# Four-step denominator sums in the last query chunk, additions placed by the attention's planner, eight probability buffers

## The chip, the cores and the metric

The kernel runs on one core of a Trainium2 chip. Its engines are TensorE (PE, with its weight loads as PEld), VectorE (DVE), ScalarE (ACT), GpSimd (POOL) and SyncE (SP), which here only issues DMAs. The metric is the device time of one execution in microseconds, less is better.

## The reference

Two layers work on two images of 256 channels and 56 x 56 = 3136 tokens: a windowed attention without softmax, then a causal attention over all tokens of an image, then a mixture of experts. The change touches the causal attention alone, in 8 heads of 32 channels:

```python
att = jnp.einsum('bhqd,bhkd->bhqk', q, k) * (1.0 / math.sqrt(HD))
att = jnp.where(causal[None, None], att, jnp.float32(-jnp.inf))
att = jax.nn.softmax(att, axis=-1)
y = jnp.einsum('bhqk,bhkd->bhqd', att, v)
```

## The kernel before

The two images run one after the other through the same code. In each, the attention makes two passes, c = 0 and c = 1, over four heads each. A pass goes through 13 chunks of queries, s = 0 to 12: twelve of 256 queries and a last one of 64. A chunk goes through its keys in steps j. A step is a tile of 128 keys, in the last chunk two tiles.

- `st` (L1317, with the causal mask L1323): PE computes scores with the keys on the partitions, into one of two PSUM banks, and ACT writes their exponential (L1227) into `probs`, a ring of `STEPS` = 6 buffers, one for a step. A step of a full chunk has two `st` parts of two heads.
- `pv` (L1336): PE multiplies a step's probabilities with the values.
- `den`: PE multiplies with `ones` for the softmax denominators. POOL first adds the probabilities of two steps (L1181) into `pairs`, a ring of `PAIRS` = 3, and PE works on the sum (L1348). The last steps of a chunk go in unsummed (L1355). An f32 matmul is two records in the trace.
- `max`, `widest`, `row`: waves of matmuls (L1286, mask L1291), whose row maxima DVE takes from PSUM (L1239, L1240, L1247). They are due some chunks ahead, since the maxima travel to the queries as a shift (L1298, L1205, a DMA).
- `out`, `invert`, `spread`, `finish`: the end of a chunk. ACT copies the two sums out of PSUM (L1212); a DMA lays the denominators on 128 partitions (L1162), DVE inverts them (L1257), one DMA writes them out (L1165) and another reads them back over the heads' lanes (L1169), and POOL multiplies (L1190, `wide<-sums`). The chunk of 64 queries needs no DMA: DVE inverts its denominators where they lie.

`attention_order` is a planner in Python. It keeps a modelled time for each engine, takes the next unit of PE's work by readiness and rank, and writes one list `order`. Every engine then works through its own part of that list in order, with semaphores between them. POOL has no entry of its own for an addition in the list: it takes an addition where the `den` that needs it stands. ACT may overwrite a buffer of `probs` once the step's `pv` and its reader, the addition or the unsummed `den`, are through.

## Time and profile before

| | |
|---|---|
| median of 3 runs | 2454.22 us (2453.38 to 2457.1) |
| profiled execution, its own time | 2455.51 us |
| its span in the trace | 2453.7 us |
| attention in the span, first image | 377 to 875 us |
| attention in the span, second image | about 1308 to 1807 us |
| busy in the whole span | PE 91%, DVE 68%, ACT 48%, POOL 42% |

The share of PE counts matmuls whose ends are modelled, so a gap in it means that PE stood, but the absence of one doesn't mean that it ran at its peak. The shares are means over stages that differ: in the attention four engines are busy at once. The code is the same for both images, and their attentions lie about 932 us apart.

### The profile page before, as it was taken

To read this page: it belongs to the slowest core of one execution; us is meant where nothing else is said; L and a number is where in the kernel's file an instruction comes from. 1 tells how busy PE (TensorE), PEld (TensorE's weight loads), DVE (VectorE), ACT (ScalarE), POOL (GpSimd) and SP (SyncE) were. 2 spreads that over 40 slices of the span, in tenths; PEclk is the share of its full clock that TensorE was granted. 3 is DMA by queue.
4 is the path that set the end of the run, shared out by engine and by line. 5 is a ranking of instruction groups with operands and counts; after the bars stand their busy time and mean duration, and the time that the engine had idled before them with its cause. 6 is when DMAs were issued, how large, how long until landed. Compare 5 with 4: busy or idle time off the path is not lost. (4 is left out here: it accounts for less than half of the span.)

```text
span 2453.7 us, 70415 instructions
## 1 busy us (share of the span) xinstructions
PE 2231.2 (91%) x30569; PEld 1304.4 (53%) x30569; DVE 1669.6 (68%) x2554; ACT 1183.9 (48%) x2106; POOL 1029.7 (42%) x624
## 2 busy tenths in 40 slices
PE   3998988999999985998997999999985899999999
PEld 2555654555555564554753555555564455555554
DVE  4766777998799444766677998799636655555554
ACT  1010125777777831110124777777842555555554
POOL 1856003777577862657002777577863000000000
PEclk9999998999999996999998999999996899999999
DMA  5001244110100054001234210110045413223130
GB/s 134 1 1 53 68 158 125 38 27 22 32 22 14 9 169 121 1 1 54 68 119 133 65 30 22 26 25 17 8 139 182 110 64 106 74 85 106 54 98 16
DMA packets 157960, 159.39 MB, mean 65 GB/s; under 512 B 46590, under 2 KB 153862, under 8 KB 156134
## 3 DMA queue, kind: packets, MB, share of 16 engines
q1 hardware_dynamic: 145984, 145.07, 20.2%
q10 hardware_dynamic: 11658, 9.74, 1.4%
q8 instruction: 242, 3.96, 0.7%
q14 instruction: 76, 0.62, 0.1%
HBM read 108.91 MB, written 45.65 MB: 63 GB/s over the span
## 5 line engine op out<-in xcount | busy, mean ns | idle before, releaser
L1227 ACT ACTIVATE probs<-banks 128x512 f32<-128x512 f32 (+1 forms) x1300 | 707.3, 580 | 183.5 <-PE banks L1317 117.9
L1181 POOL TENSOR_TENSOR pairs<-probs 128x1024 f32<-128x1024 f32 (+1 forms) x288 | 654.6, 2281 | 256.5 <-ACT probs L1227 206.2
L1239 DVE TENSOR_REDUCE top<-banks 128x3 f32<-128x1536 f32 (+5 forms) x364 | 576.4, 1583 | 132.3 <-PE banks L1286 64.5
L1317 PE MATMUL banks<-q_terms,k_terms 97*32 97x256 f16 (+1 forms) x10384 | 471.9, 268 | 13.1 <-issue 5.7
L1336 PE MATMUL banks<-probs,values 128*32 128x256 f32 (+2 forms) x5792 | 399.7, 352 | 4.2 <-ACT sums L1212 2.6
L1317 PEld LDWEIGHTS banks<-q_terms,k_terms 97*32 97x32 f16 x10384 | 233.8, 95 | 221.2 <-ACT probs L1227 108.6
L418 POOL TENSOR_TENSOR scores<-biased,nmask 112x1008 f32<-112x1008 f32 x112 | 234.2, 2105 | 167.9 <-DVE biased L514 112.3
L1842 PE MATMUL banks<-xs,w_sb 128*128 128x448 f16 x1344 | 274.7, 355 | 7.2 <-DVE xs L1770 5.3
L1864 PE MATMUL banks<-hid,w_sb 128*128 128x448 f16 x1344 | 272.4, 353 | 0.0
L1240 DVE TENSOR_REDUCE top<-banks 128x1 f32<-128x512 f32 (+5 forms) x364 | 226.4, 622 | 0.0
L1782 DVE SCALAR_TENSOR_TENSOR weighed<-gel,up_h,comb_b 128x896 f32<-128x896 f32 x112 | 129.0, 1152 | 142.9 <-ACT gel L1677 142.5
L1677 ACT ACTIVATE gel<-banks,b_sb,down_h 128x448 f32<-128x448 f32 x224 | 161.5, 723 | 110.7 <-PE banks L1842 110.6
L1842 PEld LDWEIGHTS banks<-xs,w_sb 128*128 128x128 f16 x1344 | 132.0, 98 | 131.7 <-DVE xs L1770 5.4
L1864 PEld LDWEIGHTS banks<-hid,w_sb 128*128 128x128 f16 x1344 | 130.4, 98 | 129.3 <-issue 8.5
L1790 DVE TENSOR_TENSOR hid<-weighed,hid 128x896 f16<-128x896 f32 x112 | 122.2, 1091 | 100.6 <-ACT hid L1682 100.6
L1348 PE MATMUL banks<-pairs,ones 128*32 128x256 f32 (+1 forms) x2496 | 178.1, 355 | 8.9 <-POOL pairs L1181 6.8
L1336 PEld LDWEIGHTS banks<-probs,values 128*32 128x32 f32 x5792 | 164.0, 110 | 24.3 <-ACT sums L1212 8.9
L1682 ACT ACTIVATE hid<-weighed 128x896 f16<-128x896 f32 x112 | 106.4, 950 | 137.3 <-DVE weighed L1782 137.3
L1286 PE MATMUL banks<-base 32*128 32x512 f16 (+4 forms) x1456 | 137.1, 367 | 22.0 <-PEq L697 14.8
L511 DVE TENSOR_TENSOR biased<-banks,strip 112x784 f32<-112x784 f32 x112 | 109.1, 974 | 50.1 <-PE banks L629 46.8
L453 ACT ACTIVATE wide<-summed 128x2500 f32<-128x2500 f32 x4 | 9.5, 2386 | 277.0 <-DVE summed L545 277.0
L629 PE MATMUL banks<-q_strip,keys 64*112 64x252 f32 x896 | 133.6, 416 | 0.0
(182 smaller groups left out, 2518.5 us busy)
## 6 DMA issues: line engine op xcount, KB each, us to landing
comb_b<-comb_rows SPq DMA_DIRECT2D x14, 1792.0 KB
base<-in_x SPq DMA_DIRECT2D x6, 1568.0 KB, 14.4
q_terms<-parts SPq DMA_DIRECT2D x144, 64.0 KB
keys<-in_x SPq DMA_DIRECT2D x4, 1568.0 KB, 8.7
stream_rows<-tiles SPq DMA_DIRECT2D x2, 3136.0 KB, 14.9
parts<-split SPq DMA_DIRECT2D x56, 112.0 KB, 2.9
v_rows<-v_tile SPq DMA_DIRECT2D x56, 112.0 KB, 2.8
tiles_again<-stream_rows SPq DMA_DIRECT2D x14, 448.0 KB, 9.1
```

The source lines that it names most:

```text
L418: pool.tensor_tensor(scores[0:PT, n % LAG, :].rearrange("p (h w) -> p h w", h=HC), biased[0:PT, n % 2, :].rearrange("p (h w) -> p h w", h=HC),
L1181: pool.tensor_tensor(pairs[:, n % PAIRS, :, 0:w], probs[:, step % STEPS, :, 0:w], probs[:, (step + 1) % STEPS, :, 0:w], ALU.add).then_inc( ...
L1227: act.activation(probs[0:keys, step % STEPS, h:h + heads, at:w], scores_at(ps[ST[slot[u] % len(ST)]], s, j, heads), ACT.Exp, scale=rate).t ...
L1239: dve.tensor_reduce(top[0:rows, r % 2, 0:HC - 1, kb], banks[0:rows, TRIO:TRIO + HC - 1, 0:w], AX.X, ALU.max).then_inc(max_done, 1)
L1240: dve.tensor_reduce(top[0:rows, r % 2, HC - 1:HC, kb], banks[0:rows, spare:spare + 1, 0:w], AX.X, ALU.max).then_inc(max_done, 1)
L1286: mm = pe.matmul(wave_banks[h][0:rows, 0:w], q_hi[lanes, c, 128 * i:128 * i + rows], k_hi[lanes, c, a:a + w], start=True, stop=not last, s ...
L1317: mm = pe.matmul(bank[lane:lane + span, col + at:col + w], k_terms[c][:, h + k, 128 * tile + lane:128 * tile + lane + span], q_terms[:, b, ...
L1336: mm = pe.matmul(ps[SUMS][32 * h:32 * h + 32, at:w], values[0:keys, tile, col:col + 32], probs[0:keys, step % STEPS, h, t * w + at:t * w + w],
L1348: mm = pe.matmul(ps[SUMS][32 * h:32 * h + 32, QC:QC + w], ones[:], pairs[:, pair_no[u] % PAIRS, h, t * w:t * w + w], start=False, stop=Fal ...
L1677: act.activation(gel[:, turn % 2, c, :], ps[HID[n % 4]][:, 0:SUP], ACT.Gelu, bias=b1_sb[:, turn % EXPERTS, c:c + 1], scale=down_h[:, 0:1]) ...
L1842: mm = pe.matmul(ps[HID[n % 4]][:, 0:SUP], w1_sb[:, a, e, k, c * 128:(c + 1) * 128], xs[:, g % 2, b, k, :], start=(k + a + b == 0), stop=( ...
L1864: mm = pe.matmul(ps[OUTS[c]][:, 0:SUP], w2_sb[:, a, e, k, c * 128:(c + 1) * 128], hid[:, turn % 3, b, k, :], start=False, stop=(e == EXPER ...
```

## The change

The order gets entries of their own for the additions, `("sum", c, s, j, k, engine)`: add step k to the group that begins at step j. The planner puts one where its inputs are ready, ahead of the units of PE that would start later. In full chunks a group is two steps, as before, and is added on POOL. In the last chunk a group is four steps: POOL adds the first two, DVE adds the third, POOL the fourth, and PE multiplies with `ones` once for the four. The ring of sums has 4 buffers in place of 3, and `probs` 8 in place of 6. A buffer of `probs` is free once its own addition is done. The core of the diff, with the new function that both engines call:

```diff
-STEPS, PAIRS = 6, 3
+STEPS, GROUPS_OF_SUMS = 8, 4
...
-        den += [("den", c, s, j, True) for j in range(0, last, 2)] + [("den", c, s, last, False)]
+
+        many = 4 if s == QS - 1 else 2
+        den += [("den", c, s, j, min(many, last - j)) for j in range(0, last, many)] + [("den", c, s, last, 0)]
...
+                engines = ("DVE",) if j == u[3] + 2 else ("POOL",)
+            for engine in engines:
+                time = 160 + 2.14 * w if engine == "POOL" else 70 + 1.1 * w
+                if best is None or ready < best[0]:
+                    best = (ready, engine, time, u, j)
+        return best
...
+        while True:
+            units = list(next_units())
+            best = next_sum()
+            if best is None or best[0] > max(free["PE"], min(ready for ready, _ in units)):
+                break
+            ready, engine, time, u, j = best
+            to_sum.remove((u, j))
+            order.append(("sum",) + u[1:4] + (j, engine))
+            sum_end[(u, j)] = run(engine, time, time, ready + SEM)
...
+        def add_up(engine, u):
+            _, c, s, j, k, name = u
+            n, step, w = group_no[(c, s, j)], step_of[(c, s, k)], width(s, j)
+            total = group_sums[:, n % GROUPS_OF_SUMS, :, 0:w]
+            engine.wait_ge(exp_done, exps[step])
+            if k == j + 1:
+                if n >= GROUPS_OF_SUMS:
+                    engine.wait_ge(den_done, number[grouped[n - GROUPS_OF_SUMS]] + 1)
+                first = probs[:, (step - 1) % STEPS, :, 0:w]
+            else:
+                by, count = sum_at[(c, s, j, k - 1)]
+                engine.wait_ge(sum_done[by], count)
+                first = total
+            engine.tensor_tensor(total, first, probs[:, step % STEPS, :, 0:w], ALU.add).then_inc(sum_done[name], 1)
...
-                if u in pair_no:
...
-                    pool.tensor_tensor(pairs[:, n % PAIRS, :, 0:w], probs[:, step % STEPS, :, 0:w], probs[:, (step + 1) % STEPS, :, 0:w],
-                                       ALU.add).then_inc(pair_done, 1)
+                if u[0] == "sum" and u[5] == "POOL":
+                    add_up(pool, u)
...
+                if u[0] == "sum" and u[5] == "DVE":
+                    add_up(dve, u)
```

What this does to the queues is shown at three places. In the changed kernel an addition is L1223, `wide<-sums` is L1238, the reciprocal L1308, the wave L1337, the shift's matmul L1349, `st` L1368 and L1374, `pv` L1387, a `den` L1400 or L1408.

POOL at the start of the attention, first pass, chunks 1 to 4; before:

```order
L1181 TENSOR_TENSOR pairs<-probs 128x1024 x2
L1190 TENSOR_TENSOR wide<-sums 128x256
L1181 TENSOR_TENSOR pairs<-probs 128x1024
L1190 TENSOR_TENSOR wide<-sums 128x256
L1181 TENSOR_TENSOR pairs<-probs 128x1024 x3
L1190 TENSOR_TENSOR wide<-sums 128x256
```

And of the change:

```order
L1223 TENSOR_TENSOR group_sums<-probs 128x1024 x3
L1238 TENSOR_TENSOR wide<-sums 128x256
L1223 TENSOR_TENSOR group_sums<-probs 128x1024 x2
L1238 TENSOR_TENSOR wide<-sums 128x256
L1223 TENSOR_TENSOR group_sums<-probs 128x1024 x2
L1238 TENSOR_TENSOR wide<-sums 128x256
```

The third addition, steps 2 and 3 of chunk 2, stood behind the first `wide<-sums` and now stands ahead of it. The same happens in the second pass: the first addition of chunk 3 stood behind the `wide<-sums` of chunk 0 of that pass, with 64-query rows `wide<-sums 128x64` two places ahead, and now stands ahead of both.

PE in the last chunk of the first pass, around the `pv` units of its steps 7 to 11; before (the 32x64 rows are the last chunk's, those of 256 and 128 columns the second pass's):

```order
L1336 MATMUL banks<-probs,values 32x64 x24
L1348 MATMUL banks<-pairs,ones 32x64 x8
L1336 MATMUL banks<-probs,values 32x64 x8
L1348 MATMUL banks<-pairs,ones 32x64 x16
L1298 MATMUL banks<-ident,most 4x128
L1317 MATMUL banks<-q_terms,k_terms 64x64 x4
L1323 MATMUL banks<-causal_k,ident_b 64x256
L1286 MATMUL banks<-base 128x512 x4
```

And of the change:

```order
L1387 MATMUL banks<-probs,values 32x64 x16
L1368 MATMUL banks<-q_terms,k_terms 32x256 x8
L1374 MATMUL banks<-causal_k,ident_b 32x2x128 x4
L1368 MATMUL banks<-q_terms,k_terms 32x256 x8
L1374 MATMUL banks<-causal_k,ident_b 32x2x128 x4
L1387 MATMUL banks<-probs,values 32x64 x16
```

Three of the `den` units (the x8 and the x16) stood in one row ahead of the last step's scores, the shift's matmul and a wave; now the second pass's first scores stand between the last `pv` units, and the three `den` units that are left come later, each with scores of the second pass behind it.

DVE at the end of the second pass, behind the last wave, whole; before:

```order
L1240 TENSOR_REDUCE top<-banks 64x1
L1247 TENSOR_REDUCE most<-top 64x4
L1257 RECIPROCAL denoms<-denoms 128x8 x2
L1257 RECIPROCAL sums<-sums 128x64
L1031 UNCONDITIONAL_BRANCH
```

And of the change:

```order
L1296 TENSOR_REDUCE most<-top 64x4
L1308 RECIPROCAL denoms<-denoms 128x8
L1223 TENSOR_TENSOR group_sums<-group_sums,probs 128x4x128 x2
L1308 RECIPROCAL denoms<-denoms 128x8
L1223 TENSOR_TENSOR group_sums<-group_sums,probs 128x4x128
L1308 RECIPROCAL sums<-sums 128x64
```

The reciprocal of chunk 11, the second of the 128x8 ones, has got two additions of the last chunk ahead of it, and the third behind it.

## Rows read from the trace of the kernel before

**Rows 1.** Windows: stretch, length, busy PE, PEld, DVE, ACT, POOL; second pass.

```profile
640.00:860.00 220.00, 216.52 (x5134) 124.33 (x5122) 169.65 (x183) 175.76 (x334) 164.35 (x79) 1.00 0.07 18
```

**Rows 2.** Timeline, first pass, chunk 2: start, length, engine, instruction [idle before <-releaser].

```profile
397.91 2.19 ACT L1227 ACTIVATE probs<-banks 128x512 f32<-128x512 f32 x4 [0.48 <-PE banks L1317]
...
402.45 0.73 POOL L1190 TENSOR_TENSOR wide<-sums 128x256 f32<-128x256 f32 x1 [2.56 <-DMA sums<-recip_rows]
...
403.14 2.35 POOL L1181 TENSOR_TENSOR pairs<-probs 128x1024 f32<-128x1024 f32 x1
...
405.54 0.64 PE L1348 MATMUL banks<-pairs,ones 128*32 128x256 f32 x8 [1.93 <-POOL pairs L1181]
...
407.61 0.56 DVE L1239 TENSOR_REDUCE top<-banks 128x3 f32<-128x384 f32 x1 [2.58 <-PE banks L1291]
```

**Rows 3.** Timeline, second pass, chunk 3.

```profile
663.58 0.74 POOL L1190 TENSOR_TENSOR wide<-sums 128x256 f32<-128x256 f32 x1 [5.99 <-DMA sums<-recip_rows]
...
666.75 1.70 ACT L1227 ACTIVATE probs<-banks 128x512 f32<-128x512 f32 x3 [1.32 <-POOL pairs L1181]
...
667.40 0.40 PE L1317 MATMUL banks<-q_terms,k_terms 97*32 97x256 f16 x8 [1.10 <-ACT probs L1227]
```

**Rows 4.** Windows and timeline, end of the first pass's last chunk.

```profile
628.00:630.00 2.00, 1.67 (x70) 1.37 (x67) 1.93 (x2) 1.09 (x2) 0.00 (x0) 1.00 0.00 0
...
632.00:634.00 2.00, 0.98 (x17) 0.55 (x15) 0.00 (x0) 0.32 (x2) 2.00 (x2) 1.00 0.00 0
```

**Rows 5.** Timeline of the same place, POOL and DVE.

```profile
631.57 3.71 POOL L1181 TENSOR_TENSOR pairs<-probs 128x512 f32<-128x512 f32 x3 [5.10 <-PE banks L1348]
...
634.29 1.76 DVE L1239 TENSOR_REDUCE top<-banks 128x3 f32<-128x1536 f32 x1 [3.56 <-PE banks L1286]
635.97 0.68 DVE L1240 TENSOR_REDUCE top<-banks 128x1 f32<-128x512 f32 x1
```

**Rows 6.** Waits, second image, 1300 to 1550 us: total, times, longest.

```profile
PE banks L1348 <- POOL pairs L1181: 2.0, 1, 2.0
```

**Rows 7.** Waits, second image, 1570 to 1790 us.

```profile
ACT probs L1227 <- POOL pairs L1181: 1.3, 1, 1.3
```

**Rows 8.** Timeline, last chunk of the second pass, first image.

```profile
864.02 1.27 POOL L1181 TENSOR_TENSOR pairs<-probs 128x512 f32<-128x512 f32 x1 [0.53 <-ACT probs L1227]
...
864.79 0.20 DVE L1257 RECIPROCAL denoms<-denoms 128x8 f32<-128x8 f32 x1 [29.96 <-DMA denoms<-sums]
...
865.67 1.30 ACT L1227 ACTIVATE probs<-banks 128x512 f32<-128x512 f32 x2 [0.33 <-PE banks L1317]
...
869.03 3.71 POOL L1181 TENSOR_TENSOR pairs<-probs 128x512 f32<-128x512 f32 x3 [3.74 <-PE banks L1348]
...
870.36 0.27 PEld L1348 LDWEIGHTS banks<-pairs,ones 128*32 128x32 f32 x16 [0.42 <-POOL pairs L1181]
...
872.71 0.74 POOL L1190 TENSOR_TENSOR wide<-sums 128x256 f32<-128x256 f32 x1
...
874.49 0.32 POOL L1190 TENSOR_TENSOR wide<-sums 128x64 f32<-128x64 f32 x1 [1.04 <-DVE sums L1257]
```

**Rows 9.** SP's queue at the end of chunks: issues of the DMAs.

```profile
660.22 0.53 SPq L1169 DMA_DIRECT2D sums<-recip_rows  x1
...
865.02 0.32 SPq L1165 DMA_DIRECT2D recip_rows<-denoms  x1
868.16 0.54 SPq L1169 DMA_DIRECT2D sums<-recip_rows  x1
```

**Rows 10.** DMA issues of the whole span: the last number is the median us to landing.

```profile
recip_rows<-denoms SPq DMA_DIRECT2D x48, 4.0 KB, 1.4
```

**Rows 11.** Groups by line, outside the attention: busy us, mean ns of one.

```profile
L1790 DVE TENSOR_TENSOR hid<-weighed,hid 128x896 f16<-128x896 f32 x112 | 122.2, 1091 | 100.6 <-ACT hid L1682 100.6
```

**Rows 12.** Two lines of DVE, one shape: duration ns min/median/max.

```profile
L793 DVE TENSOR_SCALAR xhat<-tiles,stats,rstd x56: 404/410/416, 275.4 to 1215.4; 112x256 f32<-112x256 f32 x56
```

**Rows 13.** The same operation while POOL adds rows of the same tile.

```profile
L1468 DVE TENSOR_SCALAR xhat<-stream,stats,rstd x56: 404/810/819, 888.0 to 1863.1; 112x256 f32<-112x256 f32 x56
```

More of the change, by code:

```diff
@@ L949, in next_units @@
         if d < len(den):
[L950 to L963 removed]
+            _, c, s, j, of = den[d]
@@ L1074, in causal_attention @@
         for u in order:
[L1075 to L1078 removed]
+            if u[0] == "den" and not u[4]:
+                read_by.update({step_of[(u[1], u[2], j)]: u for j in range(u[3], steps_of(u[2]))})
+            if u[0] == "sum":
+                read_by.update({step_of[(u[1], u[2], j)]: u for j in ((u[3], u[4]) if u[4] == u[3] + 1 else (u[4],))})
         chunks = [(c, s) for c in range(CC) for s in range(QS)]
```

92 lines of the change are left out of this document (52 added, 40 removed).

## Prediction

> **What bounds the kernel now.** I read the page's shares first, then windows over the attention, then who waited for whom, and last the timeline wherever PE stood. The change touches the attention alone. In most of its second pass PE is busy for 216.52 us of 220, DVE for 169.65, ACT for 175.76 and POOL for 164.35 [rows 1]: no engine has room to lose, PE has the least, and what there is to win lies at the few places where PE stands. The waits name two of them outright, in either image, and the timeline two more, at the end of each pass. Up to the first pass's last chunk the units of PE keep their order in the change; they differ from there on.
>
> The first place is in chunk 2 of the first pass. PE stood 1.93 us before a `den`, and DVE 2.58 us behind it [rows 2]. The reader is to see what came before: POOL's `wide<-sums` waited 2.56 us for a DMA and started at 402.45, and the addition that PE needed started behind it, at 403.14. Its inputs had been there since 400.10, the end of ACT's four exponentials (397.91 + 2.19), while POOL was idle.
>
> The second is in chunk 3 of the second pass. `wide<-sums` waited 5.99 us for its DMA, the additions stood behind it, so ACT waited 1.32 us for a buffer of `probs` and PE 1.10 us for ACT [rows 3].
>
> The third is the end of the first pass. PE was busy 1.67 and 0.98 us in two windows of 2 us [rows 4]. POOL had waited 5.10 us for a `den` to free one of its three buffers, since the planner had put these units late, then made three additions in 3.71 us with everyone behind it; DVE stood 3.56 us [rows 5].
>
> The fourth is the end of the second pass, which nothing follows: again three additions in a row, from 869.03 to 872.74, and PE's last `den` units came one by one behind them; the stage ended with POOL's two `wide<-sums`, at 874.49 + 0.32 = 874.81 [rows 8].
>
> **The sum, per image.**
>
> Term A, an addition moved ahead of a wait. In chunk 2 of the first pass the addition of steps 2 and 3 now precedes `wide<-sums`. It can run from 400.10 to 402.5, and PE reached the `den` at 405.54 - 1.93 = 403.61. The wait goes: -1.93 us. PE, DVE and ACT were all idle there, so I count it whole. What waits for a DMA now is `wide<-sums` alone, and nobody needs it soon. Bounds: -1.93 and, should another wait hold half of it, -1.0. The second image shows the same wait, 2.0 us [rows 6].
>
> Term B, the same in the second pass, with eight buffers on top. The first addition of chunk 3 now stands ahead of the wait, and ACT's exponential would look for a buffer two steps later. The 1.10 us of PE go; ACT waited as long in the second image, 1.3 us [rows 7]. This stretch is ordered anew, so a new wait of like size can come: bounds 0 and -1.32.
>
> Term C, the end of the first pass. The windows show 0.33 + 1.02 = 1.35 us of PE idle [rows 4]. The change has no chunk with more than three groups there and four buffers for them, and the units of the second pass fill in between the `pv` units. Three `den` units of eight matmuls fall away. One costs 0.27 us by its weight loads, which were as long as PE needed them for [rows 8], together 0.8. DVE gets three additions. The trace has DVE adding two tensors from SBUF at 1.091 us for 896 elements on a partition [rows 11]; for 512 that is 0.62 us if it were all per element and 1.09 if none were, and I take 0.7. They lie in a stretch in which DVE stood for 3.56 us [rows 5], so they are costed at nothing; without that cover they would cost 2.1. Behind a DVE addition that waits for POOL stand the row maxima, and PE's next wave behind these. POOL's six additions stay six. Term: -1.35 - 0.8 = -2.15, of which I take -2.1; bounds -1.0, when the new waits keep the windows as empty as they are, and -2.6.
>
> Term D, the end of the second pass. First POOL. Its additions in the change are (0,1), (0..3), (4,5), (8,9), (4..7), (8..11). The exponentials of steps 8 and 9 end at 865.67 + 1.30 = 866.97; three additions at 3.71 / 3 = 1.24 follow, so the last sum is there at 870.7 in place of 872.74: 2.0 us earlier [rows 8]. But that isn't what ends the stage then. The reciprocal of chunk 11 ran on DVE at 864.79, and now stands behind the addition of step 6. That one waits for POOL's (4,5), which ends at 864.02 + 1.27 = 865.29, and takes 0.7, so the reciprocal starts at about 866.05: 1.26 later. Its DMA chain moves with it. L1165 issued at 865.02, now 866.28; L1169 3.14 behind, now 869.42. From such an issue to a waiting `wide<-sums` took 3.36 us in chunk 3 (660.22 to 663.58) [rows 3, 9], and here at most 4.55 (868.16 to 872.71), since POOL found the data in place [rows 8, 9]. So they land between 872.78 and 873.97; I take 873.2. Then 0.74 and 0.32 us of POOL: the stage ends at 874.26 in place of 874.81. Term: -0.5. Bounds: +0.2 from the latest landing; -2.0 if the write behind L1165 takes its median of 1.4 us [rows 10] in place of 3.14, which puts the landing at 871.1 and makes the additions the end again.
>
> A + B + C + D = -1.93 - 1.10 - 2.1 - 0.5 = -5.6 us an image, and -11.3 for two. The profiled execution took 2455.51 us, so the sum gives 2444.2. It was 1.3 us above the median of the runs shown; from the median the same sum gives 2442.9. I write 2444. The bounds added up are -1.0 - 0 - 1.0 + 0.2 = -1.8 and -1.93 - 1.32 - 2.6 - 2.0 = -7.9 an image, so 2451.9 to 2439.7 from the profiled time and 1.3 less from the median.
>
> **What adds nothing.** In full chunks the additions are as many and as wide, and PE's work is the same. The deeper ring of `probs` removes no wait but those in B, C and D. POOL's longer waits for exponentials are idle time of an engine that had nothing else to do.
>
> **The rivals.**
>
> Rival 1: the stalls of PE weren't what set the pace of the second pass. DVE's row maxima are dense too, and the waves are one to three behind in the change when the same `st` is issued. Then what B and C win comes back as PE waiting for DVE, and A and D are left: -2.4 an image, 2455.5 - 4.9 = 2450.6. For it: DVE is busy for 77% of that stretch [rows 1], and its waves end well ahead of the pass, so the share is higher while they last. Against it: at both places DVE stood still itself, 3.56 us in the one [rows 5], so its waves come earlier as well. Chance 14%.
>
> Rival 2: the tail is won whole, D = -2.0 and the sum -7.1 an image: 2441.2. For it: L1165 lands in 1.4 us as a median [rows 10]. Against: both images took 3.1 here. Chance 12%.
>
> Rival 3: DVE and POOL disturb each other. One operation of one shape on DVE took 410 ns with POOL at rest and 810 ns as a median beside POOL's additions [rows 12, 13]. At that ratio DVE's additions take 1.4 us. In C this makes 2.1 us more on DVE, of which its 3.56 us of idle hide most together with the first 2.1; in D the reciprocal comes 0.7 later, so D is +0.2: -4.9 an image at best and, with 1 us of C lost, -3.9, so 2447.7. The addition of step 6 falls where POOL has just ended one, which speaks against it in D. Chance 8%.
>
> The Trainium skill, GPSIMD Engine Reference, section Key points, says that POOL shares its SBUF interfaces with DVE and that there is contention with DVE instructions that take two inputs from SBUF. By this rule the new additions, two SBUF inputs each, would be of the disturbed kind; no run here shows that pair yet, and the rows above are of an instruction with one tensor input.
>
> Rival 4, the other side: the new order of the second pass is worse than the old. One mechanism: the waves are up to three behind, at 1.76 + 0.68 us of DVE each [rows 5], that is 7.3 us; if DVE sets the pace and never catches up, the pass ends that much later. With A and D kept that is 7.3 - 2.4 = +4.9 an image, 2465.3. It decides once DVE is late by more than one wave, the 2.4 us of A and D; it is slower by more than 0.2% from two waves on. Against it: all of PE's work is there in either order, and waves that come late find PE with time, since ACT paces the stretch behind the last wave. Chance 4%.
>
> The rest, 62%, is the forecast.
>
> **Range and chances.** 2444, range 2438 to 2451: it takes in rivals 1 to 3 and the summed bounds but for their last microsecond. About 0.2% (4.9 us) is what a measurement of this kernel can tell from no change. Faster by more than that: the forecast, rivals 2 and 3 and a part of rival 1, 86%. Within 0.2%: 11%, most of it rival 1. Slower: 3%.
>
> **What would show it.** A: no wait of PE for POOL in chunk 2, and `wide<-sums` behind the addition. B: no wait of ACT for POOL. C: no window of PE below 1.9 us of 2 at the end of the first pass, and three groups of L1400. D: the last POOL addition about 2 us earlier counted from the last full chunk, then POOL's `wide<-sums` waiting for a DMA, and the reciprocal of chunk 11 about 1.3 us later behind DVE's addition. Wrong would be: DVE without idle time in the second pass and PE waiting for it (rivals 1, 4), or DVE additions of over 1 us (rival 3).

## The result, and the profile after

| | before | after |
|---|---|---|
| median, measured side by side | 2455.35 us (2453.38 to 2457.1) | 2435.35 us (2434.41 to 2440.16) |
| ratio, 95% interval | | 0.9923 (0.9906 to 0.994) |
| profiled execution, its span | 2455.51, 2453.7 us | 2436.12, 2434.3 us |

The change gains 20.0 us, 0.8%. The forecast was 11.3 us and its range ended at 2438: the direction was right, the size was not, and the result lies outside the range.

The page of the change, its span, its shares and the two groups of the additions (busy, mean ns of one, idle before and what ended it):

```profile
span 2434.3 us, 70049 instructions
...
PE 2226.7 (91%) x30377; PEld 1302.1 (53%) x30377; DVE 1682.8 (69%) x2566; ACT 1180.0 (48%) x2106; POOL 1030.9 (42%) x624
...
L1223 POOL TENSOR_TENSOR group_sums<-probs 128x1024 f32<-128x1024 f32 (+1 forms) x276 | 640.8, 2325 | 291.9 <-ACT probs L1276 249.8
...
L1400 PE MATMUL banks<-group_sums,ones 128*32 128x256 f32 (+1 forms) x2304 | 173.3, 367 | 2.7 <-POOL group_sums L1223 2.7
```

No share has moved by more than a point. The 19.4 us that the span lost must be looked for by place.

**Chunk 2 of the first pass** (the place of [rows 2]). Timeline of the change: start, length, engine, instruction.

```profile
399.39 2.19 ACT L1276 ACTIVATE probs<-banks 128x512 f32<-128x512 f32 x4 [0.48 <-PE banks L1368]
...
401.66 2.38 POOL L1223 TENSOR_TENSOR group_sums<-probs 128x1024 f32<-128x1024 f32 x1 [0.29 <-ACT probs L1276]
...
404.01 0.74 POOL L1238 TENSOR_TENSOR wide<-sums 128x256 f32<-128x256 f32 x1
```

The addition starts 0.08 us behind the exponentials (399.39 + 2.19 = 401.58) and `wide<-sums` comes behind it. No row of PE has a wait for POOL here.

**Chunk 3 of the second pass** (the place of [rows 3]), POOL's queue:

```profile
651.07 2.38 POOL L1223 TENSOR_TENSOR group_sums<-probs 128x1024 f32<-128x1024 f32 x1 [4.63 <-ACT probs L1276]
...
657.54 2.37 POOL L1223 TENSOR_TENSOR group_sums<-probs 128x1024 f32<-128x1024 f32 x1 [1.18 <-ACT probs L1276]
659.88 0.74 POOL L1238 TENSOR_TENSOR wide<-sums 128x256 f32<-128x256 f32 x1
```

The first row is the first addition of the chunk, which had stood behind `wide<-sums`; the second row is the chunk's third addition, and `wide<-sums` behind it finds its data in place. From here to the last `den` units of the pass neither PE nor ACT waits for POOL.

**The end of the first pass** (the place of [rows 4, 5]), windows of 2 us with the busy time of PE, PEld, DVE, ACT and POOL:

```profile
628.00:630.00 2.00, 1.80 (x72) 1.57 (x73) 2.00 (x2) 1.00 (x3) 1.31 (x2) 1.00 0.07 13
630.00:632.00 2.00, 1.69 (x69) 0.99 (x58) 1.97 (x6) 1.69 (x4) 0.24 (x1) 1.00 0.26 64
632.00:634.00 2.00, 1.76 (x73) 1.42 (x72) 2.00 (x2) 0.91 (x4) 1.27 (x1) 1.00 0.32 72
```

The deep hole of 0.98 is gone, but three shallow ones stand in its place: 0.20 + 0.31 + 0.24 = 0.75 us, where there were 1.35. And here is what DVE's additions cost, two of the three that are made here:

```profile
623.40 1.27 POOL L1223 TENSOR_TENSOR group_sums<-probs 128x512 f32<-128x512 f32 x1 [1.95 <-ACT probs L1276]
...
623.85 1.37 DVE L1223 TENSOR_TENSOR group_sums<-group_sums,probs 128x512 f32<-128x512 f32 x1
...
631.19 0.69 DVE L1223 TENSOR_TENSOR group_sums<-group_sums,probs 128x512 f32<-128x512 f32 x1
```

One shape, 1.37 us behind an addition of POOL that is still running, and 0.69 while POOL rests.

**The end of the second pass** (the place of [rows 8, 9]):

```profile
856.53 0.60 ACT L1260 ACTIVATE sums<-banks 128x512 f32<-128x512 f32 x1 [0.22 <-PE banks L1408]
...
860.23 0.20 DVE L1308 RECIPROCAL denoms<-denoms 128x8 f32<-128x8 f32 x1
860.45 0.32 SPq L1204 DMA_DIRECT2D recip_rows<-denoms  x1
...
862.58 1.68 DVE L1223 TENSOR_TENSOR group_sums<-group_sums,probs 128x512 f32<-128x512 f32 x1 [2.16 <-POOL group_sums L1223]
863.56 0.55 SPq L1208 DMA_DIRECT2D sums<-recip_rows  x1
...
864.41 1.26 POOL L1223 TENSOR_TENSOR group_sums<-group_sums,probs 128x512 f32<-128x512 f32 x1 [0.70 <-DVE group_sums L1223]
...
867.00 1.06 POOL L1238 TENSOR_TENSOR wide<-sums 128x256 f32<-128x256 f32 x2 [1.33 <-DMA sums<-recip_rows]
867.12 0.55 DVE L1308 RECIPROCAL sums<-sums 128x64 f32<-128x64 f32 x1 [2.85 <-ACT sums L1260]
```

POOL's first `wide<-sums` waits for the DMA, as forecast. But its second one, which ends the stage, needs this last reciprocal, and that is there only at 867.12 + 0.55 = 867.67, when the first `wide<-sums` (0.74 us) is nearly through. So two chains end together here: the DMA, and PE's last sums with the copy and the reciprocal behind them. Run f2 below tells them apart.

**One yardstick for the whole attention.** ACT copies the sums out of PSUM once for a chunk. I take the time of that copy counted from the first one of the same image, so that what happened ahead of the attention drops out, and compare it with the same copy before:

| copy of (pass, chunk) | before, image 1 | after, image 1 | after, image 2 |
|---|---|---|---|
| (0, 2) | 22.53 us | -2.13 | -2.17 |
| (0, 4) | 53.61 | -2.43 | -3.17 |
| (0, 10) | 202.09 | -2.43 | -3.16 |
| (1, 3) | 287.44 | -6.46 | -7.02 |
| (1, 11) | 477.78 | -7.32 | -7.87 |
| (1, 12) | 488.95 | -8.21 | -9.02 |

From PE's first score to its first matmul behind the attention (L1504, now L1557) it was 495.57 and 496.15 us in the two images and is 487.10 and 487.81: -8.5 and -8.3. That is 16.8 us of the 19.4. The other 2.6 us lie in stages whose code is the same, and executions of one kernel differ by as much (2453.38 to 2457.1 us before); I follow them no further.

The forecast had 5.6 us an image, measured are 8.4. By chunk (1, 11) the terms A, B and C should have given 5.1, and 7.3 and 7.9 are there. Most of what is missing came in the second pass, in an order that I had costed at nothing.

### The profile page after: what moved, and what is told of

Its sections match the earlier page's. It is cut to its first block and busy times, and to the rows that moved or that the text cites. A ratio compares the mean times of both kernels' runs of the same rounds, so it can differ in the third digit from the quotient of the medians.

```text
span 2434.3 us, 70049 instructions
## 1 busy us (share of the span) xinstructions
PE 2226.7 (91%) x30377; PEld 1302.1 (53%) x30377; DVE 1682.8 (69%) x2566; ACT 1180.0 (48%) x2106; POOL 1030.9 (42%) x624
## 5 line engine op out<-in xcount | busy, mean ns | idle before, releaser
L1223 POOL TENSOR_TENSOR group_sums<-probs 128x1024 f32<-128x1024 f32 (+1 forms) x276 | 640.8, 2325 | 291.9 <-ACT probs L1276 249.8
L1368 PE MATMUL banks<-q_terms,k_terms 97*32 97x256 f16 (+1 forms) x10384 | 471.3, 268 | 12.3 <-issue 6.9
L1387 PE MATMUL banks<-probs,values 128*32 128x256 f32 (+2 forms) x5792 | 393.8, 352 | 1.3 <-ACT sums L1260 0.6
L1368 PEld LDWEIGHTS banks<-q_terms,k_terms 97*32 97x32 f16 x10384 | 231.8, 95 | 215.7 <-ACT probs L1276 103.1
L1387 PEld LDWEIGHTS banks<-probs,values 128*32 128x32 f32 x5792 | 164.0, 110 | 23.1 <-ACT sums L1260 5.3
L1400 PE MATMUL banks<-group_sums,ones 128*32 128x256 f32 (+1 forms) x2304 | 173.3, 367 | 2.7 <-POOL group_sums L1223 2.7
L1337 PE MATMUL banks<-base 32*128 32x512 f16 (+4 forms) x1456 | 137.1, 367 | 19.6 <-PEq L697 12.9
```

What stands on the lines that cost most here:

```text
L1223: engine.tensor_tensor(total, first, probs[:, step % STEPS, :, 0:w], ALU.add).then_inc(sum_done[name], 1)
L1337: mm = pe.matmul(wave_banks[h][0:rows, 0:w], q_hi[lanes, c, 128 * i:128 * i + rows], k_hi[lanes, c, a:a + w], start=True, stop=not last, s ...
L1368: mm = pe.matmul(bank[lane:lane + span, col + at:col + w], k_terms[c][:, h + k, 128 * tile + lane:128 * tile + lane + span], q_terms[:, b, ...
L1387: mm = pe.matmul(ps[SUMS][32 * h:32 * h + 32, at:w], values[0:keys, tile, col:col + 32], probs[0:keys, step % STEPS, h, t * w + at:t * w + w],
L1400: mm = pe.matmul(ps[SUMS][32 * h:32 * h + 32, QC:QC + w], ones[:], group_sums[:, group_no[u[1:4]] % GROUPS_OF_SUMS, h, t * w:t * w + w], s ...
```

## The experiments

**The theories.** Theory 1: besides A to D there is a gain from the order itself. The planner, with eight buffers of `probs` and groups of four, issues the second pass in another order, in which more of the score work is issued beside the waves and less outside them. Theory 2: the ring of eight buffers gains by itself, since ACT can run ahead of its readers on the chip. Theory 3: additions in groups of four, with DVE in them, unload POOL.

The ratios, each beside the kernel before on one chip (the change: 0.9923, 0.9906 to 0.994). The intervals of e3, e5, e6 and f1 overlap with that of the change, so what tells these kernels apart is the yardstick, in one execution with two images each:

| run | what it is | median us | ratio | 95% |
|---|---|---|---|---|
| e1_placed_only | additions placed, 6 and 3 buffers, pairs | 2445.91 | 0.9969 | 0.9958 to 0.998 |
| e4_rings_only | before, 8 and 4 buffers | 2451.16 | 0.9991 | 0.9981 to 1.0001 |
| e2_placed_and_rings | change, pairs everywhere | 2446.69 | 0.9967 | 0.9956 to 0.9977 |
| e3_fours_six_buffers | change, 6 buffers of `probs` | 2439.13 | 0.9943 | 0.9925 to 0.9961 |
| e5_plan6_ring8 | planned with 6, run with 8 | 2438.42 | 0.9932 | 0.9915 to 0.9949 |
| e6_thirds_on_pool | all additions on POOL | 2438.18 | 0.993 | 0.9913 to 0.9946 |
| e7_tail | change, another end | 2434.23 | 0.9909 | 0.9893 to 0.9926 |
| e8_fours_from_11 | groups of four from chunk 11 on | 2459.9 | 1.0019 | 1.001 to 1.0029 |
| f1_ahead2 | `AHEAD` 2 | 2441.01 | 0.9947 | 0.993 to 0.9964 |
| f2_ahead5 | `AHEAD` 5 | 2434.93 | 0.992 | 0.9903 to 0.9937 |
| f3_slack60 | `SLACK` 60 | 2616.35 | 1.0668 | 1.0646 to 1.069 |
| g1_slack130 | `SLACK` 130 | 2446.8 | 0.9971 | 0.9961 to 0.9981 |
| g2_before_reordered | before, `SLACK` 100, `AHEAD` 5 | 2451.95 | 0.9993 | 0.9979 to 1.0008 |
| g3_ahead5_tail | `AHEAD` 5 and the end of e7 | 2433.09 | 0.9921 | 0.9905 to 0.9936 |

### The parts alone

e1, the placing alone, on the change:

```diff
-STEPS, GROUPS_OF_SUMS = 8, 4
+STEPS, GROUPS_OF_SUMS = 6, 3
-        many = 4 if s == QS - 1 else 2
+        many = 2
```

> Placement alone: additions have their own places in the order, but six buffers of probs, three of sums and pairs in the last chunk too. PE's order is that of before to the last unit, only POOL's queue differs. The theory of the recorded prediction (single stalls are removed, each worth what PE stood): terms A and B go, 2 x (2.1 + 1.1) = 6.4 us faster than before; the ends of both passes stay as they were. Rival (the deeper ring and the order that it allows give most of the gain): A alone, about 4.5 us, and the stall in chunk 3 of the second pass stays, since six buffers are still six.

This kernel has PE's order of before, unit for unit, so it measures A and B alone. On the yardstick it stands, in the two images, at -2.13 and -2.17 at copy (0, 2), at -1.86 and -1.85 at (0, 4), at -2.08 and -1.75 at (1, 1), at -3.35 and -3.01 at (1, 3) and still at -3.36 and -3.06 at (1, 11). So A is 2.1 us, of which up to 0.4 had gone again by (1, 1); B is 1.27, and nothing gives it back over the 190 us behind. The hole at the end of the first pass is there as before:

```profile
628.00:630.00 2.00, 0.79 (x11) 0.44 (x11) 0.00 (x0) 0.24 (x1) 2.00 (x3) 1.00 0.01 0
```

e4, the rings alone, on the kernel before:

```diff
-STEPS, PAIRS = 6, 3
+STEPS, PAIRS = 8, 4
```

> Rings alone: the kernel of before with eight buffers of probs and four of sums, POOL's additions still where the den stands. PE's order changes from the last chunk of the first pass on. Theory of the prediction: A stays, B goes with two more buffers, the 1.35 us of PE idle at the end of the first pass go: 2 x (1.1 + 1.35) = 4.9 us faster than before. Rival (the ring gives most of the gain between the first pass's last chunk and chunk 4 of the second, which measured 4.9 us an image): 8 to 10 us faster.

At (1, 11) it stands at -0.14 and -1.10. Without the placing, the rings and the order planned with them are worth little.

e2, the placing and the rings without the groups of four:

```diff
-        many = 4 if s == QS - 1 else 2
+        many = 2
```

> Placement and rings, but pairs in the last chunk: no groups of four and nothing added on DVE. If the parts add up by the theory of the prediction: A, B and 1.35 us of C, 2 x (2.1 + 1.1 + 1.35) = 9.1 us faster than before, so the groups of four would be worth the other 11. By the rival, 2 x (2.1 + 4.5) = 13 us faster, and the groups of four are worth 5 to 7.

At (1, 11) -3.03 and -2.96, no better than e1. It has e4's order of PE, unit for unit. Between passes it is behind e1: -0.68 and -0.61 at (1, 1).

e3, the groups of four without the ring of eight:

```diff
-STEPS, GROUPS_OF_SUMS = 8, 4
+STEPS, GROUPS_OF_SUMS = 6, 4
```

> The whole change but for the deeper ring of probs, which stays at six: groups of four in the last chunk, placement, four buffers of sums. Theory of the prediction (eight buffers of probs are worth little by themselves): as the whole change less 1 to 2 us, 18 us faster than before. Rival (eight buffers give most of it): at most 10 us faster, and ACT or PE waits for additions at the end of the first pass.

From (0, 10) to (1, 11) it gains 2.94 and 2.78 us where e1 gains 1.49 and 1.23. The difference is term C: 1.45 and 1.55. To the change, which gains 4.89 and 4.71 over the same stretch, 1.9 us an image are still missing. They need the groups of four and the eight buffers together. How far this yardstick is to be trusted, runs of one order show: from (0, 10) to (1, 11) the change, e6 and e7 have the same order of PE and gain between 4.33 and 5.25 us, e3 and e5 between 2.71 and 2.94. The gap between the two orders is clear of this.

### Is it the ring or the order?

e5 gives the chip the eight buffers and the planner six:

```diff
-        return max(pv_end.get(pv[n - STEPS], NEVER), summed.get(pv[n - STEPS], NEVER)) + SEM if n >= STEPS else 0
+        return max(pv_end.get(pv[n - 6], NEVER), summed.get(pv[n - 6], NEVER)) + SEM if n >= 6 else 0
```

> The changed kernel with its order planned as if probs had six buffers (the same PE order as in the run with six), but with eight buffers in fact. From the first pass's last chunk to the last full chunk of the second pass, the change won 4.9 us an image in the trace and the same with six buffers 2.9. Theory 1, the deeper ring wins by the order that it allows PE: this run is like the one with six buffers, 14 us faster than before. Theory 2, it wins by buffers that are free earlier whatever the order: like the change, 19 us faster.

It stands at -4.53 and -4.56 at (1, 11), from (0, 10) on -2.72 and -2.78: e3 again, not the change. On the chip, two more buffers give nothing; what is gained, the planner gained. Theory 2 falls.

e6 leaves the order and puts all additions on POOL:

```diff
         order = attention_order()
+        order = [u[:5] + ("POOL",) if u[0] == "sum" else u for u in order]
```

> The changed kernel with PE's order untouched, but the third addition of each group of four on POOL in place of DVE, so POOL has nine additions in a last chunk and DVE none. Theory 1, DVE's part costs more than it hides, since an addition of DVE beside one of POOL took 1.4 to 1.7 us in the trace and 0.69 alone: no change at the end of the first pass, and the end of the second within 0.5 us of the change. Theory 2, two engines are what makes the groups of four pay: POOL's chain is three additions or 3.7 us longer, PE waits for it, and the kernel is 2 to 5 us slower than the change.

It is at -7.41 and -6.48 at (1, 11), with the change, and loses 0.9 us an image from there to the end. DVE's part pays at the tail and nowhere else, and theory 3 is left with that. In both images of e6 the write behind `recip_rows<-denoms` landed after 1.40 us, and the stage still ended later than in the change. The whole of e6 is not told apart from the change by its ratio.

e8 makes groups of four in chunk 11 too, where an addition has 1024 elements:

```diff
-        many = 4 if s == QS - 1 else 2
+        many = 4 if s >= QS - 2 else 2
```

> The changed kernel with groups of four in chunk 11 as well, in both passes: six den units of 0.43 us less on PE for each pass, 10 us in all for two images, and six additions of 1024 elements more on DVE for each pass, 1.2 us alone or up to 3 beside POOL. Theory 1 (PE sets the pace and the additions hide on DVE): 3 to 6 us faster than the change in the first pass; nothing in the second, where ACT's exponentials set the pace in chunk 11. Theory 2 (DVE's additions delay the row maxima and POOL): no faster or slower.

Beside the kernel before, it loses 5.2 us in chunk 11 of the first pass and 4.1 and 4.0 in that of the second, and ends slower. DVE's additions of chunk 11 in both passes of the first image, and windows of PE's busy time and granted clock (the number before the last two):

```profile
L1223 DVE TENSOR_TENSOR group_sums<-group_sums,probs 128x1024 f32<-128x1024 f32 x10 | 18.7, 1874 | 17.2 <-POOL group_sums L1223 17.2
```

```profile
605.00:615.00 10.00, 7.64 (x152) 3.88 (x151) 9.82 (x11) 5.94 (x13) 5.60 (x4) 0.87 0.01 2
615.00:625.00 10.00, 9.74 (x198) 5.00 (x190) 4.98 (x5) 6.38 (x13) 8.38 (x4) 0.79 0.02 3
...
865.00:870.00 5.00, 4.20 (x47) 2.00 (x48) 0.69 (x1) 1.90 (x4) 4.06 (x4) 0.50 0.01 2
```

Three things come together, and no run separates them. The ten additions took between 1.21 and 3.31 us each, since four of them began while an instruction of POOL was still running, and DVE stood 17.2 us in front of them, waiting for POOL; in the first pass its row maxima are queued behind. In the second pass the group itself is late: ACT waited 3.0 us for it and PE 3.0 in two waits. And TensorE's clock fell: in chunk 11 of the first pass it was 0.87 and 0.79 behind PE's gaps, where the change has 1.00 with PE busy 9.79 and 9.95 us in the same windows. That is worth up to (1 - 0.87 + 1 - 0.79) x 10 = 3.4 us by estimate, if PE set the pace there. From 865 to 870 us it was 0.50, which is 1.2 GHz in place of 2.4, after PE had been busy 2.99 us of the five before. PE's order differs from the change's as well, from chunk 11 of the first pass on, and the `den` units saved are five a pass, not six.

### What the order changes

I count ACT's exponentials of `st` in two stretches of the second pass: beside its last 78 waves, and between the last wave and the copy (1, 11). Windows over the exponentials alone (length, ACT busy, count), before:

```profile
636.60:826.90 190.30, 139.46 (x258) 1.00 0.09 21
826.90:862.40 35.50, 30.83 (x56) 1.00 0.03 8
```

After:

```profile
635.20:826.40 191.20, 141.77 (x263) 1.00 0.08 20
826.40:856.50 30.10, 25.48 (x46) 1.00 0.03 8
```

The bounds are the last waves and the copies, in the kernel before

```profile
826.88 0.35 DVE L1239 TENSOR_REDUCE top<-banks 64x3 f32<-64x192 f32 x1
...
862.37 0.60 ACT L1212 ACTIVATE sums<-banks 128x512 f32<-128x512 f32 x1 [0.22 <-PE banks L1355]
```

and in the change

```profile
826.37 0.35 DVE L1288 TENSOR_REDUCE top<-banks 64x3 f32<-64x192 f32 x1 [0.37 <-PE banks L1342]
```

with the copy at 856.53, above. Counted from the first copy of the image, the last wave comes at 442.3 before and 440.3 after. The reader is to see that the gain of the second pass isn't made where the waves are: 78 of them take 190 or 191 us in both. It is made outside them. What sets the pace beside the waves? All engines there, before and after:

```profile
636.60:826.90 190.30, 187.55 (x4452) 107.74 (x4452) 171.60 (x183) 148.63 (x285) 135.46 (x67) 1.00 0.09 21
635.20:826.40 191.20, 190.06 (x4536) 108.89 (x4532) 171.99 (x182) 150.31 (x290) 139.14 (x68) 1.00 0.08 20
```

DVE is busy for 90% of it, with 1.76 + 0.68 us for a full wave, and stood 17 to 18 us waiting for PE; PE is busy for 99%. So DVE comes close but doesn't set the pace alone: g1 below has the same waves through in 183.3 us, with twenty fewer exponentials beside them. That PE's own work sets it fits the 99%, but isn't shown, since the ends of matmuls are modelled. Behind the last wave an exponential costs 35.5 / 56 = 0.63 us, since ACT paces that stretch (30.83 of 35.50 us busy, and hardly a wait for PE in it; DVE all but idle), and five more are now issued beside the waves, where a score costs less.

Against e3, in the second image, it adds up so (counted from the first copy): the 78 waves begin at 249.1 and not 247.9, +1.2; they take 191.1 and not 188.9, +2.2; the rest takes 30.2 and not 35.5, -5.3. The sum is -1.9 us, the missing term. I call it E.

The test: the planner takes, of the units that could start within `SLACK` = 120 ns of the earliest, the one that ranks first, and the waves rank first; and it lets them run `AHEAD` = 4 chunks ahead. Both numbers change nothing but the order. First 2 for `AHEAD`:

```diff
-    SEM, DRAIN, READ, SHIFT_IN, SLACK, AHEAD, NEVER = 55, 100, 205, 2600, 120, 4, 1e18
+    SEM, DRAIN, READ, SHIFT_IN, SLACK, AHEAD, NEVER = 55, 100, 205, 2600, 120, 2, 1e18
```

> The changed kernel with the planner's look-ahead for waves, AHEAD, at 2 chunks in place of 4: only the order changes. Counted in the order from the second pass's second wave of tile 8 on (78 waves), the change issues 262 st parts beside these waves and 55 behind the last; here it is 254 and 48, and the 78 waves begin 15 st parts later. Theory (the stretch with waves takes some 190 us whatever is issued beside it, at 0.2 us for each st part, and outside it an st part costs 0.6 us of ACT, so what counts is how many are issued beside waves): 8 less, 3 us an image or 6 us slower than the change. Rival (only what is left behind the last wave counts, 0.6 us each): 7 less there, 4 us an image or 8 us faster.

With 5 for `AHEAD`:

> The same with AHEAD at 5: 263 st parts beside the 78 waves and 72 behind the last, the 78 waves begin 18 st parts earlier. Theory (parts beside waves count): 1 more than in the change, no difference within 2 us. Rival (parts behind the last wave count): 17 more, 10 us an image or 20 us slower.

With 60 for `SLACK`:

> The changed kernel with the planner's SLACK, the time by which it lets a unit of higher rank come late, at 60 ns in place of 120: only the order changes, in both passes. 266 st parts beside the 78 waves and 38 behind the last. Theory (parts beside waves count): 4 more, 1.6 us an image in the second pass, 3 us faster in all, unless the first pass, which is ordered anew as well, gives it back. Rival (parts behind the last wave count): 17 less, 20 us faster.

f1 and f2 came out as theory 1 said, by the yardstick: f1 0.24% behind the change (some 6 us; at (1, 11) 4.3 and 3.8 us behind in the two images; the two intervals overlap), f2 level with it. f3 did not. It is 6.7% slower, and its trace shows another regime. The page's row of the granted clock, the waits of PE from 640 to 860 us (total, times, longest) and two windows:

```profile
PEclk9999989889988897999998989988898699999999
```

```profile
PE banks L1337 <- DVE top L1288: 11.1, 11, 1.9
PE banks L1368 <- DMA q_terms<-shift: 4.1, 5, 2.2
```

```profile
500.00:560.00 60.00, 53.46 (x1118) 29.12 (x1114) 45.19 (x45) 39.84 (x73) 36.25 (x18) 0.89 0.10 27
640.00:860.00 220.00, 201.16 (x4621) 115.37 (x4621) 152.24 (x174) 150.63 (x285) 133.53 (x68) 0.92 0.07 19
```

The waves come late, PE waits for DVE and for shifts, and the granted clock is 0.89 and 0.92: part of the time at 1.2 GHz in place of 2.4. The whole loss lies in the attentions, 578 us each from the first score on, where the change has 487 and 488. The change, in the same stretch as the second window:

```profile
640.00:860.00 220.00, 218.38 (x5236) 126.06 (x5224) 169.72 (x182) 175.41 (x335) 166.02 (x81) 1.00 0.07 17
```

f3 does more than move some scores, so it is no test of the theory. It is a warning how near this order is to an edge.

Then the other way, 130 for `SLACK`, which takes waves earlier and pushes scores behind them:

> The changed kernel with SLACK at 130 ns in place of 120, only the order changes. The count of st parts ahead of the 78 waves is the same as in the change (317 behind their first), and so is that beside the first pass's waves, but beside the 78 waves there are 242 in place of 262, and 75 are left behind the last wave in place of 55. Theory (a part beside waves costs about 0.2 us, one outside 0.6): 20 x 0.4 = 8 us an image, 16 us slower than the change, all of it in the second pass. Rival (the change's extra gain came from stalls that its groups and rings remove, not from how many parts stand beside waves): within 3 us of the change.

```profile
636.50:819.80 183.30, 131.86 (x243) 1.00 0.08 21
819.80:862.30 42.50, 36.81 (x67) 1.00 0.03 7
```

Twenty fewer exponentials beside the waves shorten that stretch by 7.9 us, 0.4 each, and 21 more behind them lengthen the rest by 12.4, 0.6 each. That is the mechanism, seen in its two prices, 0.4 us beside the waves and 0.6 behind them. The size was missed: the second pass lost 3.5 us against the change, and I had expected some 8, since I had put 0.4 us on each exponential moved where the two prices differ by 0.2. Another 2.5 and 3.0 us came from the first pass, whose order had changed as well, against what I expected. Together that is the 0.48% (12 us) measured.

Last, the kernel before with nothing but an order like the change's:

```diff
-    SEM, DRAIN, READ, SHIFT_IN, SLACK, AHEAD, NEVER = 55, 100, 205, 2600, 120, 4, 1e18
+    SEM, DRAIN, READ, SHIFT_IN, SLACK, AHEAD, NEVER = 55, 100, 205, 2600, 100, 5, 1e18
```

> The kernel of before, its rings, pairs and POOL's places as they were, with only the planner's SLACK at 100 ns and AHEAD at 5: 262 st parts beside the 78 waves in place of 257, as many as in the change. Theory: 5 x 0.4 = 2 us an image, 4 us faster than before, with the stalls of terms A and B still there. Rival (the order by itself is worth nothing without the change): no difference from before.

As a whole it is inconclusive, 0.9993 with 1 inside the interval. Its second pass gained 2.8 and 2.9 us between (0, 10) and (1, 11), without any addition moved; its first pass, ordered anew too, lost 2.4 and 0.7. So an order alone is worth some 3 us an image in the second pass, also in the kernel before.

The orders but for f3 and e8, with the `st` parts of the second pass counted in the list (beside the last 78 waves, and behind the last one to the end of the pass) and the gain from copy (0, 10) to copy (1, 11):

| order | beside | behind | gain, image 1 | image 2 |
|---|---|---|---|---|
| g1, `SLACK` 130 | 242 | 75 | 1.43 us | 1.25 |
| f1, `AHEAD` 2 | 254 | 48 | 0.86 | 0.94 |
| e3, planned with 6 | 258 | 64 | 2.94 | 2.78 |
| the change | 262 | 55 | 4.89 | 4.71 |
| f2, `AHEAD` 5 | 263 | 72 | 5.50 | 5.34 |
| without groups of four: e4, the rings alone | 252 | 68 | 0.46 | 0.68 |
| e2, placed, with the rings | 252 | 68 | 1.23 | 1.11 |
| before | 257 | 64 | 0 | 0 |
| e1, placed alone | 257 | 64 | 1.49 | 1.23 |
| g2, reordered alone | 262 | 73 | 2.77 | 2.86 |

What counts is the number beside the waves, not the one behind the last: of those above with groups of four f1 has the fewest behind and gains least, f2 has 72 and gains most, since its waves begin 11 us earlier. Two orders don't fit and stand outside the table: f3 has 266 beside, the most of all, and loses 54 us over this stretch; e8 has 263 and loses 5.7 and 4.9. In both PE waits and the clock falls, so the count says something only where it doesn't. From 254 to 263 the gain grows by about 0.5 us for each part; g1, at 242, should by that have lost more than it did, and e4 and e2, at 252, lose nothing that shows. So the count gives the direction and, near the change, the size; it isn't a law, and what else in an order matters stays open.

### The end of the second pass

e7 takes the reciprocal of chunk 11 back ahead of DVE's addition, and leaves out the last group of the second pass, whose steps PE multiplies unsummed (the loop over the tiles of a step isn't shown):

```diff
-        last = n - 2 + n % 2
+        last = n - 2 + n % 2 if (c, s) != (CC - 1, QS - 1) else 8
...
         order = attention_order()
+        inv, third = ("invert", CC - 1, QS - 2), ("sum", CC - 1, QS - 1, 4, 6, "DVE")
+        order.remove(inv)
+        order.insert(order.index(third), inv)
```

> The changed kernel with its very end reworked: in the last chunk of the second pass steps 8 to 12 go to PE unsummed, five den units of 0.27 us in the place of a group and three additions, and the reciprocal of chunk 11 stands ahead of DVE's addition of step 6. Theory of the prediction's term D (the end is held by two chains, POOL's additions and the DMAs behind the reciprocal, and both must be shortened): the stage ends about 1.2 us earlier an image than in the change, 2 to 2.5 us in all, 21 us faster than before. Rival (the DMAs' latency alone holds it and varies by itself): no difference from the change.

```profile
857.95 0.60 ACT L1263 ACTIVATE sums<-banks 128x512 f32<-128x512 f32 x1 [0.22 <-PE banks L1412]
...
860.83 0.32 SPq L1207 DMA_DIRECT2D recip_rows<-denoms  x1
...
862.24 0.55 SPq L1211 DMA_DIRECT2D sums<-recip_rows  x1
...
865.56 1.35 PE L1412 MATMUL banks<-probs,ones 128*32 128x64 f32 x72
...
867.91 0.32 POOL L1241 TENSOR_TENSOR wide<-sums 128x64 f32<-128x64 f32 x1 [1.39 <-DVE sums L1311]
```

Behind the copy (1, 11), the next stage's first matmul comes after 10.63 us (857.95 to 868.58), where the change takes 11.89 and the kernel before 12.78. The stage now ends with PE's sums and DVE's reciprocal; the second DMA was issued 1.41 us after the first, where the change and the kernel before have 3.11 and 3.14. Part of the 1.26 us is this shorter landing, which the edit doesn't explain: with 3.11 us between the two, the first `wide<-sums` would have come 1.7 us later and the stage, by estimate, ended 0.3 us later in this image and 0.7 in the other. In the whole time, 0.9909 against 0.9923, the intervals overlap.

What a shorter landing alone is worth is seen in f2, whose end of the pass is coded like the change's. In its first image the two DMAs stand 3.2 us apart, in its second 1.43:

```profile
1780.50 0.32 SPq L1204 DMA_DIRECT2D recip_rows<-denoms  x1
1781.93 0.54 SPq L1208 DMA_DIRECT2D sums<-recip_rows  x1
...
1785.69 0.74 POOL L1238 TENSOR_TENSOR wide<-sums 128x256 f32<-128x256 f32 x1
1787.47 0.32 POOL L1238 TENSOR_TENSOR wide<-sums 128x64 f32<-128x64 f32 x1 [1.04 <-DVE sums L1308]
```

The first `wide<-sums` waits for no DMA here, and runs 1.4 us earlier behind the copy (1, 11) than in the first image. The stage ends at the same place, 11.2 us behind that copy in both images (11.5 and 11.4 in the change), since the second `wide<-sums` waits for DVE's reciprocal. So a faster DMA alone was worth nothing in f2, and at most 0.2 us in the change (its second image).

g3 puts this on f2's order:

> The version that the runs so far point to: the change with AHEAD at 5 and with the reworked end of the second pass (steps 8 to 12 of its last chunk unsummed on PE, the reciprocal of chunk 11 ahead of DVE's addition of step 6). 263 st parts beside the 78 waves as against 262, and 1.2 us an image at the end: 2 to 3 us faster than the change, 22 us faster than before. If the two knobs disturb each other, no better than the change.

It has the lowest median of all, 2433.09 us, but its ratio is 0.9921: neither better than the change nor than e7 by more than they are uncertain.

## Why the prediction fell short

**Term A** held: no wait of PE for POOL in chunk 2, 2.1 us against 1.93. Some 0.3 to 1.0 us more appear at chunk 4. They differ between two images of one order (e3 stands at -1.32 and -3.14 there), so I don't count them as an effect of an edit.

**Term B** held: 1.27 us against 1.10, shown by e1 alone. e1 has six buffers, so it was the place of the addition and not the deeper ring that removed the wait.

**Term C** was right in its mechanism and too large: 1.5 us (e3 against e1) against 2.1. The windows say why. The hole of 1.35 us became three that sum to 0.75, a gain of 0.6 and not 1.35; with the 0.8 estimated for the three `den` units that is 1.4. The list said that no window would be below 1.9, and three are.

**Term D** was right in the events that it named and left one chain out. The stage ended 0.9 us earlier in either image, against 0.5 (0.9 and 1.15 by the copy (1, 12)). The reciprocal came 860.23 - 856.53 = 3.70 us behind the copy (1, 11) and not 864.79 - 862.37 = 2.42: 1.28 later, forecast 1.26. From its issue to `wide<-sums` the DMA took 3.44 us (863.56 to 867.00), where I had taken 3.8; that makes the difference. POOL's last addition ended 1.23 us earlier (9.14 against 10.37 behind the copy), not 2.0, since the DVE addition ahead of it took 1.68 us and not 0.7. The chain left out is PE's last sums, their copy and DVE's reciprocal: rows 8 had shown POOL waiting 1.04 us for it before its last `wide<-sums`, and in the change it ended level with the DMA. Had the DMA landed sooner still, the stage would have ended no sooner in the first image and 0.2 us sooner in the second.

**The step that failed** is "The deeper ring of `probs` removes no wait but those in B, C and D", under "What adds nothing". The sentence is true of the ring on the chip, as e5 shows. It is wrong for the planner, which sees the ring and the groups and writes another order from them. That order I had costed at nothing, and had only as a danger in rival 4. It was worth 1.9 us an image, E, or 3.8 in all; without it the same kernel would have stood at about 2439, inside the range. On the yardstick the terms now read: A 2.1, chunk 4 0.3, C 1.5, B 1.3, E 1.9, D 0.9 make 8.0 in the first image, where 8.2 are measured at copy (1, 12), and with 1.0 for chunk 4 and 1.15 for D 9.0 in the second, where 9.0 are. Each of them is a difference of two kernels or two copies, so their sum has to close and proves nothing by itself. (Over the whole attention it was 8.5 and 8.3, because the stretch ahead of the first copy differs by 0.3 and 0.5 us between the executions, and that behind the last one by 0.2 in the second image.)

That PE's work is the same in full chunks was the wrong thing to count. It is the same, but a score moved out of the stretch beside the waves frees 0.4 us there (g1) and costs 0.6 behind them. The order and the trace of before held part of that: how many `st` parts stand beside the waves in either order (257 and 262), and that behind the last wave ACT paces the rest at 0.63 us each. Why this order and not another gains, beyond the count, stays open. The last 2.6 us of the 19.4 lie outside the attention and no term could have held them; without them the result would have been at the edge of the range, so in part it was chance that it fell outside.

**The rivals.** Rival 1 did not come: DVE is busy for 90% beside the waves, more than the 77% of the longer stretch, but it doesn't set the pace there (g1), and B, made in that stretch, wasn't given back (e1: -3.35 to -3.36 over 190 us). Rival 2 did not come: the first DMA took 3.11 us again. Nor would it have been worth 2.0 us: in f2's second image it took 1.43, and the stage ended only 0.2 us earlier than in the change's same image. Rival 3 is right in its fact, 1.37 to 1.68 us where POOL's addition had begun first, and so is the rule of the Trainium skill, GPSIMD Engine Reference, Key points, which expects contention for instructions of DVE with two inputs from SBUF. It hardly cost time: e6, without any addition on DVE, is no faster up to the tail. In e8, where the additions are twice as long and fall beside the waves, the kernel is slower than before, and there I can't tell their length, their wait for POOL and the fallen clock apart. Rival 4 didn't come with the change. f3, 60 ns of `SLACK` away, is an order in which it did; g1, 10 ns away, gives back more than half of the gain but stays faster than the kernel before.

## What to carry to other kernels

When a planner writes the order, its resources are an edit of the order too: build the new order and count, for each stretch with its own pace, how much work of the other engines is issued there and how much is left for the stretch behind it, and price the move from rows of either stretch. What one instruction gains by standing ahead of a wait can be read off a trace to some tenths of a us; what a new order gains doesn't show in the waits. And before a wait at the end of a stage is priced, every chain that ends there is to be followed: where two end together, shortening one gains nothing.

## What the runs showed of the hardware

Additions on DVE and on POOL whose inputs both lie in SBUF delay each other, and which one pays depends on which began first. 128x512 in f32 took 0.69 us on DVE and 1.27 on POOL undisturbed. In the change POOL was first each time (by 0.45, 0.41 and 0.14 us): DVE took 1.37, 1.41 and 1.68 us, POOL its usual 1.26 to 1.29. In f2 DVE was first once, by 0.26 us:

```profile
625.99 0.68 DVE L1223 TENSOR_TENSOR group_sums<-group_sums,probs 128x512 f32<-128x512 f32 x1
...
626.25 1.54 POOL L1223 TENSOR_TENSOR group_sums<-probs 128x512 f32<-128x512 f32 x1 [1.74 <-ACT probs L1276]
```

DVE lost nothing there and POOL 0.27 us; in f3 POOL began 0.01 us behind DVE and took 1.81. In these pairs the later one stood for most of the time that both were running: DVE lost 0.68, 0.72 and 0.99 us of a common 0.82, 0.86 and 1.13. So an addition on DVE is cheap beside POOL if it is issued first. The Trainium skill, VectorE: DVE Perf Modes, in its section on the TRN2 errata, gives (N + 151) / 0.96 ns for such an addition, 691 ns for 512: the trace agrees with its 0.69 for the undisturbed ones.

In f3 the granted clock was 0.92 in the stretch from 640 to 860 us, in which PE waited again and again and was busy for 201.16 us; in the change, busy for 218.38, it was 1.00. Over the whole first attention (380 to 950 us) it was 0.91, so of the 91 us that this attention is longer at most some 50, 0.09 x 570, are the clock's by estimate, and the rest are waits.

The write behind `recip_rows<-denoms` at the end of the second pass landed after 1.4 us in both images of e6, e7 and g3 and in one of f2, and after 2.3 to 3.3 us in all others, 3.1 in the change. The two images of f2 run one order of one kernel and have 1.4 and 3.2, so the order alone doesn't make the difference. What does stays open.
